# Last layer: odd groups get shift and maximum in one VectorE pass, GpSimd subtracts the maximum

### What does this kernel compute?

```python
def attention(q, k, v, mask):
    scores = jnp.einsum('bhqd,bhkd->bhqk', q, k) / jnp.sqrt(jnp.float32(HD))   # 16 heads of 16
    scores = scores * mask - 10000.0 * (1.0 - mask)
    probs = jax.nn.softmax(scores, axis=-1)
    return jnp.einsum('bhqk,bhkd->bhqd', probs, v)
x = hidden_states + merge_heads(attention(...self...)) @ w_ao + b_ao
x = x + merge_heads(attention(...cross...)) @ w_co + b_co
return x + mlp(layernorm(x))
```

### Which lines change?

In the last layer, odd groups no longer go through GpSimd's shift and VectorE's plain maximum. VectorE's `shift_and_max` adds the shift in place and leaves the negated sum and its minimum, GpSimd's `below_max` subtracts, and ScalarE takes one exponent over the four heads. VectorE's order within a round changes with it. In attention 1 the fourth group of a round is subtracted by GpSimd too, as the other three were, and has one exponent. In the third layer, VectorE's split of the second half of the normed input moves from the start of step 2 into step 3, behind that step's maximum.

```diff
--- before.py
+++ after.py
@@ -772,7 +772,6 @@
     SHARE = ROWS // hd
     W = 32
     NM = 8
-    BY_POOL = TILES - 1
     with ExitStack() as stack:
         sb = env.scoped(stack)
         masked = sb(name + "_masked", [P, NM, 4, S])
@@ -873,8 +872,7 @@
             pool.wait_ge(before.down, before.main)
             for r in range(ROUNDS):
                 for j in range(TILES):
-                    if j < BY_POOL:
-                        subtract_max(4 * r + j)
+                    subtract_max(4 * r + j)
                 if r == 1:
                     before.pool_bias(pool)
                 if r % RPS == RPS - 1 and r // RPS + 2 < B:
@@ -974,15 +972,8 @@
         def _(act):
             def exponents(g):
                 wait(act, turned, g - 3)
-                r, j = divmod(g, TILES)
-                if j < BY_POOL:
-                    act.wait_ge(shifted, BY_POOL * r + j + 1)
-                    ins = act.activation(probs[:, g % 4, :, :], masked[:, g % NM, :, :], ACT.Exp)
-                else:
-                    act.wait_ge(max_done, g + 1)
-                    for h in range(4):
-                        ins = act.activation(probs[:, g % 4, h, :], masked[:, g % NM, h, :], ACT.Exp,
-                                             bias=nmax[:, g % NM, h:h + 1], scale=-1.0)
+                act.wait_ge(shifted, g + 1)
+                ins = act.activation(probs[:, g % 4, :, :], masked[:, g % NM, :, :], ACT.Exp)
                 ins.then_inc(exp_done, 1)
 
             def evict_probs(g):
@@ -1636,6 +1627,8 @@
                     dve.tensor_reduce(nmax[:, b % 2, :],
                                       SB[b % 2][:, 0:2 * T].rearrange("p (h t) -> p h t", t=T)[:, :, 0:S + 1],
                                       X, ALU.max, negate=True).then_inc(max_done, 1)
+                    if b == 3 and isinstance(turn, int) and turn == 0:
+                        norms[layer].dve_split(dve, 1)
                 if live(LT):
                     wait(dve, turned, g - LT + 1)
                     wait(dve, pv_done, g - LT - 1)
@@ -1672,8 +1665,7 @@
                 norms[layer].dve_normalise(dve, 1)
 
                 def first(b):
-                    if b == 2:
-                        norms[layer].dve_split(dve, 1)
+                    pass
 
                 def stats_of(b):
                     dve.wait_ge(added, (PAIRS * (layer + 1) - 1) * B + b + 1)
@@ -2037,6 +2029,11 @@
             t = g % 4
             return [2 * t, 2 * t + 1, HEADS // 2 + 2 * t, HEADS // 2 + 2 * t + 1]
 
+        def fused(g):
+
+
+            return g % 2 == 1
+
         def mask_of(r):
             return mask_self[:, 0, :] if r < B else mask_cross[:, r - B, :]
 
@@ -2122,6 +2119,11 @@
                                        group_mask[:, :].unsqueeze(2).to_broadcast([P, SHARE, S]), ALU.mult)\
                         .then_inc(staged, 1)
 
+            def below_max(g):
+                pool.wait_ge(max_done, g + 1)
+                pool.tensor_tensor(masked[:, g % NM, :, :], nmax[:, g % NM, :].unsqueeze(2).to_broadcast([P, 4, S]),
+                                   masked[:, g % NM, :, :], ALU.subtract).then_inc(shifted, 1)
+
             def add_shift(g):
                 pool.wait_ge(masked_done, g + 1)
                 pool.tensor_tensor(masked[:, g % NM, :, :], masked[:, g % NM, :, :],
@@ -2162,7 +2164,10 @@
             pool.wait_ge(shift_done, 1)
             for r in range(ROUNDS):
                 for j in range(TILES):
-                    add_shift(4 * r + j)
+                    if fused(4 * r + j):
+                        below_max(4 * r + j)
+                    else:
+                        add_shift(4 * r + j)
                 p, odd = (r + 4) // 2, r % 2
                 if p < NORMS and not odd:
                     norm_rstd(p)
@@ -2305,11 +2310,15 @@
         @block.scalar
         def _(act):
             def exponents(g):
-                act.wait_ge(max_done, g + 1)
                 wait(act, turned, g - 3)
-                for h in range(4):
-                    ins = act.activation(probs[:, g % 4, h, :], masked[:, g % NM, h, :], ACT.Exp,
-                                         bias=nmax[:, g % NM, h:h + 1])
+                if fused(g):
+                    act.wait_ge(shifted, g + 1)
+                    ins = act.activation(probs[:, g % 4, :, :], masked[:, g % NM, :, :], ACT.Exp)
+                else:
+                    act.wait_ge(max_done, g + 1)
+                    for h in range(4):
+                        ins = act.activation(probs[:, g % 4, h, :], masked[:, g % NM, h, :], ACT.Exp,
+                                             bias=nmax[:, g % NM, h:h + 1])
                 ins.then_inc(exp_done, 1)
 
             def evict_probs(g):
@@ -2385,6 +2394,15 @@
                 dve.tensor_tensor(masked[:, g % NM, :, :], SB[j][:, :].rearrange("p (h n) -> p h n", n=S),
                                   mask_of(r).unsqueeze(1).to_broadcast([P, 4, S]), ALU.mult).then_inc(masked_done, 1)
 
+            def shift_and_max(g):
+
+                dve.wait_ge(masked_done, g + 1)
+                for h in range(4):
+                    own = masked[:, g % NM, h, :]
+                    ins = dve.tensor_tensor_reduce(own, own, shift_of(g // 4), -1.0, HUGE, ALU.add, ALU.min,
+                                                   nmax[:, g % NM, h:h + 1])
+                ins.then_inc(max_done, 1)
+
             def maximum(g):
                 dve.wait_ge(shifted, g + 1)
                 dve.tensor_reduce(nmax[:, g % NM, :], masked[:, g % NM, :, :], X, ALU.max, negate=True)\
@@ -2469,18 +2487,17 @@
                 if on:
                     apply_mask(g)
                     apply_mask(g + 1)
+                    maximum(g)
+                    shift_and_max(g + 1)
                     apply_mask(g + 2)
-                    maximum(g)
                 between(r, 0)
                 if on:
                     apply_mask(g + 3)
-                    maximum(g + 1)
+                    maximum(g + 2)
                 between(r, 1)
                 if on:
-                    maximum(g + 2)
+                    shift_and_max(g + 3)
                 between(r, 2)
-                if on:
-                    maximum(g + 3)
                 between(r, 3)
 
 
```

### Where does the old version spend its time?

The page is one execution under the profiler, slowest core; times in us unless marked ns, Lnnn a source line. Parts: engine busy times, 40 slices in busy tenths (PEclk is TensorE's granted clock), DMA queues, the critical chain, the costliest instruction groups (busy, mean ns, idle before and its releaser), DMA issues. The chain is left out here.

```text
span 1055.5 us, 22234 instructions
## 1 busy us (share of the span) xinstructions
PE 956.2 (91%) x7145; PEld 791.5 (75%) x7145; DVE 641.9 (61%) x2142; ACT 570.3 (54%) x1640; POOL 392.4 (37%) x459
## 2 busy tenths in 40 slices
PE   6978888899999999998999999999788788888789
PEld 5744446788898998976989999898578566665468
DVE  3265666656556666584666656657784686667492
ACT  2368775554454544534555454453241688888640
POOL 2188743222211222021222202200522887775360
PEclk9889999999999999998999999999899899999899
DMA  3420001101001110010011000000500000000001
GB/s 113 119 91 2 2 2 52 51 31 41 25 23 33 40 40 18 22 40 11 31 41 42 10 30 10 0 0 1 169 14 2 1 2 2 2 2 2 1 1 40
DMA packets 30582, 30.50 MB, mean 29 GB/s; under 512 B 2955, under 2 KB 29478, under 8 KB 30502
## 3 DMA queue, kind: packets, MB, share of 16 engines
q1 hardware_dynamic: 29158, 28.34, 8.6%
q10 hardware_dynamic: 1344, 1.15, 0.3%
HBM read 28.43 MB, written 1.05 MB: 28 GB/s over the span
## 5 line engine op out<-in xcount | busy, mean ns | idle before, releaser
L1549 ACT ACTIVATE la_probs<-bank,la_nmax 128x129 f32<-128x129 f32 x256 | 92.1, 365 | 229.0 <-DVE la_nmax L1636 229.0
L1644 DVE COPY la_probsT<-bank 128x256 f32<-128x256 f32 x128 | 53.9, 421 | 165.3 <-PE bank L1428 165.3
L1304 POOL CAST la_wo_hi<-la_wo_raw 128x512 fp32r<-128x512 f32 x16 | 9.8, 614 | 322.0 <-PE bank L89 321.8
L87 PE MATMUL bank<-la_wo_hi,la_o_lo 128*128 128x256 f32 x256 | 82.7, 323 | 1.2 <-DVE x L1665 1.2
L2311 ACT ACTIVATE at_probs<-at_masked,at_nmax 128x128 f32<-128x128 f32 x256 | 82.0, 408 | 2.6 <-DVE at_nmax L2390 2.6
L1652 DVE TENSOR_SCALAR la_probs_n<-la_probs,la_rinv 128x129 f32<-128x129 f32 x256 | 79.9, 355 | 4.5
L1441 PE MATMUL bank<-la_probsT,la_v 128*128 128x128 f32 x512 | 79.5, 278 | 3.2 <-DVE la_o_lo L1660 2.6
L1406 PE MATMUL bank<-la_kT,la_qT 128*128 128x130 f32 x512 | 79.2, 277 | 1.9 <-ACT la_qT L1532 1.0
L87 PE MATMUL bank<-la_w_hi,ctx_lo 128*128 128x256 f32 x256 | 72.5, 283 | 1.1 <-ACT la_v L1540 1.1
L1406 PEld LDWEIGHTS bank<-la_kT,la_qT 128*128 128x128 f32 x512 | 68.0, 190 | 6.5 <-issue 6.2
L1441 PEld LDWEIGHTS bank<-la_probsT,la_v 128*128 128x128 f32 x512 | 67.3, 192 | 7.2 <-issue 7.0
(11 more groups left out here) (305 smaller groups left out, 2929.8 us busy)
## 6 DMA issues: line engine op xcount, KB each, us to landing
la_w_raw<-in_L_xattn_wq SPq DMA_DIRECT2D x16, 256.0 KB, 2.9
la_w_raw<-in_L_xattn_wk SPq DMA_DIRECT2D x16, 256.0 KB, 3.3
la_w_raw<-in_L_xattn_wv SPq DMA_DIRECT2D x16, 256.0 KB, 3.6
la_wo_raw<-in_L_xattn_wo SPq DMA_DIRECT2D x16, 256.0 KB, 2.7
L_xattn_w_fc<-in_L_xattn_w_fc SPq DMA_DIRECT2D x2, 1024.0 KB, 10.9
L_xattn_w<-in_L_xattn_w SPq DMA_DIRECT2D x2, 1024.0 KB, 9.4
ctx_tok<-in_ctx ACTq DMA_DIRECT2D x1, 1024.0 KB, 8.1
x<-in_x SPq DMA_DIRECT2D x1, 1024.0 KB, 8.2
```

What stands on the lines that cost most here:

```text
L87: pe.matmul(out, ll, rh, start=start and k == 0, stop=False)
L1549: ins = act.activation(probs[:, b % 2, h, 0:S + 1], SB[b % 2][:, h * T:h * T + S + 1], ACT.Exp, bias=nmax[:, b % 2, h:h + 1], accum_out=de ...
L1644: dve.tensor_copy(probsT[:, (b - LT) % 2, :], TB[:, 0:2 * S]).then_inc(turned_out, 1)
```

### What were the times without the change?

| | us |
|---|---|
| median of 3 runs | 1064.09 (1057.07 to 1064.28) |
| profiled execution | 1057.23 |
| its span in the trace | 1055.5 |
| PE / DVE / ACT / POOL busy over the span | 956.2 / 641.9 / 570.3 / 392.4 |
| last layer's maxima (first to last start) | 822.8 to 982.2 |
| attention 1's fused pass (first to last start) | 53.0 to 158.5 |
| in 880 to 900: PE / DVE / ACT / POOL busy | 17.44 / 14.64 / 18.18 / 14.27 |
| in 100 to 120: PE / DVE / ACT / POOL busy | 17.77 / 11.35 / 15.82 / 17.44 |

### What did the forecast say?

The prediction took a serial loop between the in-order GpSimd and VectorE queues to bound the last layer's rounds: 1064 us, plus 41 for the last layer, less 2 for attention 1, gives 1103 us, range 1080 to 1120.

### Faster or slower?

Run time went up by 2.5%.

The changed kernel takes 1086.48 us (median of 4 runs, 1085.68 to 1087.82), the kernel before beside it 1060.58 us. The ratio is 1.025, with a 95% interval of 1.0211 to 1.0288. The forecast was 1103 us.

The account below looks back on a forecast made before the run.

Parts of the forecast that it names:

- ScalarE's saving: Last layer: one exponent over four heads instead of four saves ScalarE some 0.67 us in 32 of 64 groups.
- one serial loop: Last layer: in-order GpSimd and VectorE queues wait on each other; rounds average 13.3 us against 10.6, adding 40 over 15.
- the work that VectorE does between: Last layer, VectorE between a round's two fused passes: normalise, add and statistics or h_hi, 1.6 to 2.5 us.
- a fused pass of four heads: Last layer, VectorE: four times about 0.25 us, estimated from attention 1's 0.286 us each; 1.0 us together.
- The last layer was to cost 41 us: Last layer: 40 us from the loop, some 4 from cross weights' splits, 3 back from last rounds without staging.
- The base of 1064: Whole kernel: the 1064 us that the forecast sum starts from, before adding 41 and taking off 2.
- The late split: Third layer: VectorE's later split of the normed input, counted as nothing.
- attention 1's fourth group: Attention 1, 16 groups: ScalarE loses 0.67 us, GpSimd gains 1.04 each; 2 us gained overall.
- The strongest rival: Last layer: masks run two rounds ahead, loop has slack, ScalarE's saving arrives; about 1043 us; faster by over 1%: 0.08.

### Where the prediction was right, and where it was off

**The main cause.** The last layer's new form, in which VectorE shifts and takes the maximum of every second group and GpSimd subtracts it, makes a serial loop of two in-order queues. GpSimd's subtraction waits for VectorE's fused pass, the shift behind it in GpSimd's queue can't pass it, and VectorE's next maximum waits for that shift. A round takes 12.7 us instead of 10.6. The outcome is slower, as forecast, and inside the stated range. The change with the last layer put back takes 1049.69 us, and the change takes 1086.48: this part costs 36.8 us. Four more runs show the loop. Taking away GpSimd's subtraction alone, with VectorE's queue unchanged, gave 1058.37 us, 28 us back; the other 9 belong to the fused pass and the new order on VectorE, and lie in the first four rounds. Moving GpSimd's side work from behind the round's last subtraction to ahead of it, with the same instructions, gave 1066.44 us, 20 back. A fill of 0.95 us added to GpSimd in each of 16 rounds cost 14.2 us in the changed kernel and 4.4 us with the old last layer, there in the first four rounds alone.

**ScalarE's saving was read rightly and was worth nothing.** The prediction had 0.67 us less in each of 32 groups. The one exponent takes 0.629 us where four took 1.27 together, and ScalarE's busy time over the kernel fell by 29 us, attention 1's 16 groups included. Before, ScalarE was full in this stage (18.18 of 20 us); after, it is busy 10 to 14 of 20 and waits.

**The loop was foreseen, one stretch of it goes another way, and it was taken too long.** The prediction had each round as one serial loop and summed 12.3 us after an even round and 14.2 after an odd one. (It gave 1.6 to 2.5 us for the work that VectorE does between; with 1.6 after an even round and 2.5 after an odd one its terms add up to 11.5 and 14.2, so gaps would be counted in only one of the two.) From the end of one round's last fused pass to the next the trace shows 11.8 (903.15 to 914.99) and 13.6 (889.54 to 903.15). After an odd round the path is the foreseen one. After an even round it isn't. The prediction had GpSimd go from its reciprocal root through the staging straight into the next shift, with the masks ready. In the trace VectorE's normalisation waits 1.82 us for the root, the masks stand behind it, and GpSimd idles 0.83 us until the first mask is done; from the subtraction's start to the shift's are 3.7 us, where the prediction's terms give 2.9. The terms that were too large are VectorE's own: a fused pass of four heads takes 0.93 us and not 1.0, because the next pass starts 0.21 us after the one before, and the work between took 1.3 and 2.2 us, where the prediction had 1.6 to 2.5. So a round grew by 2.1 us and not by 2.7. The last layer was to cost 41 us and cost 36.8.

**The rest of the miss.** The forecast of 1103 us was 16.5 too high. The base of 1064 was the median of three runs; beside the experiments the kernel before takes 1057.83, which makes 6.3. The late split, counted as nothing, gave 5.2 us when it was put alone into the kernel before (1052.59 us), and attention 1's fourth group 2.9 rather than 2: 6.1 more than foreseen. The last layer's 4.2 are the remainder. The shares mix runs taken at different times (the kernel before took 1060.58 us beside the changed kernel), so each is good to some 3 us. The term that failed in kind is the late split, put at nothing without a reason. It moves VectorE's split of the normed input behind a maximum for which ScalarE waits: with it alone, ScalarE's idle time ended by the third layer's maxima fell from 229.0 to 224.7 us and this layer's exponents spanned 3.0 us less. The other 2.2 of the 5.2 us stay open.

**The strongest rival fell.** It said that the masks run ahead of TensorE and that the loop has slack, which would have given 1043 us with ScalarE's saving in full. Within a round the masks do run ahead, but GpSimd can't use them: the shift of an even group is queued behind the subtraction of the odd one. At the start of every second round from the sixth to the fourteenth they don't even run ahead: GpSimd waited 0.83 us for them each time. The granted TensorE clock, 1.00 in most of the last layer's attentions before and 0.83 to 1.00 after (0.957 over the span against 0.972), doesn't set the rounds either: 0.95 us more on GpSimd in each round came out in full, which it wouldn't if TensorE were what a round waits for, and with GpSimd's order alone changed the clock of 880 to 980 us was 1.00 again.

### What carries over to other kernels?

When a step is moved from one in-order engine to another, follow the two queues once around before adding up busy times: if each queue holds, one behind the other, an instruction that waits for the other engine, the whole path around is serial, and idle time on both engines is no slack. A known small instruction put into the suspected loop tells it at once: here 0.95 us in each of 16 rounds came out as 14.2 us, and as 4.4 us where the loop was absent. Work that only passes by in such a queue should stand where that engine waits anyway; but look at what it will then run beside.

### What did the runs show of the hardware?

- A fused VectorE pass that reads two tiles in SBUF was held up beside some GpSimd instructions. With GpSimd's side work moved, one of 0.28 us took 1.40: it started at 886.25, GpSimd's h_lo ran from 886.19 to 887.49, and the pass ended at 887.65. The 15 passes that started within an h_lo, in this kernel and in the one without GpSimd's subtraction, took 1.39 to 1.42 us, and those that started within GpSimd's staging 0.69. Beside the reciprocal root, 0.71 us on 128x2, they kept their 0.28 to 0.30. The Trainium skill, "SBUF — State Buffer", section "Who interferes with whom", says that a VectorE instruction with two SBUF inputs contends with a GpSimd instruction that reads SBUF, and that the lock on the ports they share is exclusive; the passes beside h_lo and the staging agree, those beside the root weren't held up. In the changed kernel the two never overlapped, since GpSimd was waiting for the pass. By the same section a reduction never contends on trn2, and the 64 maxima of the kernel before, with GpSimd busy beside many of them, took 0.669 to 0.689 us, which agrees too.
- The cast of h_hi took 0.42 us with GpSimd idle and 1.06 with GpSimd's bias beside it (884.56 to 885.83, the cast from 885.06).
- GpSimd's subtraction of a maximum spread over 128 columns takes 1.04 us for 512 columns, its addition of the shift, read anew for each head, 1.28.
